# Queries and keys copied straight from SBUF to SBUF, one transfer a slot, instead of through DRAM

### What is the reference?

```python
h = tok(x)                                  # (64, 250, 192): spectrum, mel, log, dct, projection
q = split_heads(layernorm(h) @ wq.T + bq)   # 12 heads of 16
k = split_heads(layernorm(h) @ wk.T + bk)
v = split_heads(layernorm(h) @ wv.T + bv)
logits = einsum('bhtd,bhsd->bhts', q, k) / sqrt(16)      # causal
h = h + (softmax(logits) @ v merged) @ wo.T
h = h + ffn(layernorm(h))                   # quantised, table lookup of 64 codes
```

### Which lines change?

The copy in DRAM is gone. Each of the six slots of queries and of keys is written by its own transfer from the part in SBUF, 64 pieces of 500 bytes into 16 partitions by 4 heads: twelve transfers a group in place of eight. The six slots of the first part are started when that part is ready, then the four of the second and the two of the third. All of them stand at the ticks where the stores stood, and so does the wait for the logits of two rows before. The parts may be overwritten when the copies of the row before have landed; before, when the stores had.

```diff
-KEPT_FIRST = (slice(0, 2, 1), slice(0, 3, 2))
-KEPT_REST = (slice(2, 4, 1), slice(1, 4, 2))
-COPIES = (((0, 3, 0), (1, 3, 3)), ((0, 4, 0), (1, 2, 4)))
+COPIED = (((0, 1, 3), (2, 4), (5,)), ((0, 2, 5), (1, 4), (3,)))
 SP_STORE = (19, 29, 61)
-SP_LOAD = (43, 61, 67)
-        GROUP_STORES = 16 * 4
-        GROUP_LOADS = 16 * 4
+        GROUP_COPIES = 16 * 2 * SLOTS
-            def keep_parts(G):
...
-            def bring_copies(G):
+            def copy_parts(G):
                 r, g = divmod(G, GROUPS)
                 p = r % 2
-                sp.wait_ge(parts_out[g], GROUP_STORES * (r + 1))
+                sp.wait_ge(part0_ready, G + 1)
                 if r >= 2:
                     sp.wait_ge(logits_done, HEADS * (r - 2) + GROUP * (g + 1))
-                for side, dst in enumerate((queries[p], keys[p])):
-                    for first, count, at in COPIES[side]:
-                        sp.dma_start(
...
+                for part, ready in enumerate((part0_ready, part1_ready, part2_ready)):
+                    if part:
+                        sp.wait_ge(ready, G + 1)
+                    for side, dst in enumerate((queries[p], keys[p])):
+                        for slot in COPIED[side][part]:
+                            sp.dma_start(
+                                dst[slot * HD:(slot + 1) * HD, g * GROUP:(g + 1) * GROUP, :],
+                                parts[g][side * 64:(side + 1) * 64, part, :]
+                            ).then_inc(copies_in[p][g], 16)
             for t in range(END):
                 for g, due in enumerate(SP_STORE):
                     for r in rows_due(t, due, FRONT_AT):
-                        keep_parts(r * GROUPS + g)
-                for g, due in enumerate(SP_LOAD):
-                    for r in rows_due(t, due, FRONT_AT):
-                        bring_copies(r * GROUPS + g)
+                        copy_parts(r * GROUPS + g)
                 for r in rows_due(t, SP_RESULT, BACK_AT):
                     store(r)
...
             # scores(n), on TensorE
-                    pe.wait_ge(copies_in[p][h // GROUP], GROUP_LOADS * (r // 2 + 1))
+                    pe.wait_ge(copies_in[p][h // GROUP], GROUP_COPIES * (r // 2 + 1))
...
             # part0(r, g), on ScalarE
-                    act.wait_ge(parts_out[g], GROUP_STORES * r)
+                    act.wait_ge(copies_in[(r - 1) % 2][g], GROUP_COPIES * ((r - 1) // 2 + 1))
```

More of the change, by code:

```diff
@@ L60 @@
 SLOTS = 6
-KEPT = 4
-KEPT_FIRST = (slice(0, 2, 1), slice(0, 3, 2))
-KEPT_REST = (slice(2, 4, 1), slice(1, 4, 2))
-COPIES = (((0, 3, 0), (1, 3, 3)), ((0, 4, 0), (1, 2, 4)))
+COPIED = (((0, 1, 3), (2, 4), (5,)), ((0, 2, 5), (1, 4), (3,)))
 KQ_ROWS = SLOTS * HD
@@ L292, in audio_tower @@
         left = [sb(f"left{p}", [128, NT]) for p in range(2)]
-        parts_kept = [nc.dram_tensor(f"parts_kept{g}", (2, KEPT, 64, NT), BF16,
-                                     kind="Internal").ap() for g in range(GROUPS)]
         queries, keys = ([sb(f"{name}{p}", [128, HEADS, NT], BF16) for p in range(2)]
@@ L378, in audio_tower @@
         part2_ready = sem("part2_ready")
-        parts_out = [sem(f"parts_out{g}") for g in range(GROUPS)]
         copies_in = [[sem(f"copies_in{p}_{g}") for g in range(GROUPS)] for p in range(2)]
```

### Where does the old version spend its time?

How to read it: one execution, slowest core, us unless ns; L and a number is a source line. 1 busy time by engine, 2 the same in 40 slices (tenths; PEclk the granted TensorE clock), 3 DMA queues, 4 the chain that set the end, 5 groups by cost and what they waited for, 6 DMA issues and landing times.

```text
span 218.9 us, 4898 instructions; the slowest of 8 cores (209.4 to 218.9 us)
## 1 busy us (share of the span) xinstructions
PE 184.2 (84%) x1520; PEld 137.8 (63%) x1520; DVE 135.3 (62%) x605; ACT 112.3 (51%) x282; POOL 81.1 (37%) x214
## 2 busy tenths in 40 slices
PE   7698785994997899798799889988998999977680
PEld 2363663782865687676568667857786876755450
DVE  5603991335355778768756986698597696354640
ACT  2031743354358458577567756764765656643020
POOL 8602341144036237356504643643563333030300
PEclk9856998558599999999999999999999999999999
DMA  5792157535615555436666165635546630010101
GB/s 91 184 234 68 35 87 116 117 72 108 97 30 116 128 101 126 89 78 131 124 123 153 37 144 118 129 66 120 134 107 121 157 90 7 1 38 0 35 0 41
DMA packets 25436, 20.54 MB, mean 94 GB/s; under 512 B 16972, under 2 KB 25089, under 8 KB 25409
## 3 DMA queue, kind: packets, MB, share of 16 engines
q1 hardware_dynamic: 24487, 19.87, 43.0%
q10 hardware_dynamic: 922, 0.34, 0.9%
HBM read 12.37 MB, written 7.68 MB: 92 GB/s over the span
## 4 chain that ended last, share of the span: by engine, by line
PE 40%; DMA 17%; DVE 13%; SPq 8%; issue 7%; POOL 7%; ACT 5%; ACTq 0%; POOLq 0%; DVEq 0%
DMA keys<-parts_kept 7%; DMA queries<-shift_rows 6%; PE back_ps L788 4%; SPq L517 4%; DVE score_ps L1336 3%; PE back_ps L822 3%; DVE x L1379 3%; PE mix_ps L634 2%; PE front_ps L659 2%; PE mix_ps L746 2%; PE score_ps L679 2%; PE logits_ps L715 2%; PE mix_ps L744 2%; PE logits_ps L623 2%; SPq L504 2%
## 5 line engine op out<-in xcount | busy, mean ns | idle before, releaser
L1336 DVE CUSTOM_DVE_ANT_0 score_ps<-score_ps,later_keys 125x125 f32<-125x125 f32 x192 | 63.2, 376 | 33.3 <-PE score_ps L680 32.8
L1032 ACT ACTIVATE probs<-logits_ps 125x375 f32<-125x375 f32 x96 | 44.7, 486 | 16.4 <-PE logits_ps L719 11.8
L679 PE MATMUL score_ps<-keys,queries 96*125 96x250 bf16 x96 | 28.5, 299 | 5.9 <-DMA keys<-parts_kept 4.7
L715 PE MATMUL logits_ps<-later_keys_t,ident_b 125*125 125x250 bf16 x96 | 27.7, 288 | 5.0 <-DMA queries<-shift_rows 3.0
L1336 DVE DVE_READ_ACCUMULATOR2_ANT peak<- 125x1 f32 x192 | 26.9, 140 | 0.0
L717 PE MATMUL logits_ps<-queries,keys 99*125 99x250 bf16 x96 | 26.6, 277 | 0.0
L1154 POOL CAST shift_parts<-peak 125x8 bf16<-125x8 f32 x24 | 4.6, 192 | 52.6 <-DVE peak L1336 52.6
L1136 POOL TENSOR_TENSOR left<-whole,parts 128x250 f32<-128x250 f32 x24 | 16.0, 666 | 19.3 <-ACT parts L996 19.3
L679 PEld LDWEIGHTS score_ps<-keys,queries 96*125 96x125 bf16 x96 | 13.9, 144 | 13.8 <-DMA keys<-parts_kept 6.5
L680 PE MATMUL score_ps<-keys,queries 96*125 96x125 bf16 x96 | 21.8, 228 | 0.0
L719 PE MATMUL logits_ps<-queries,keys 99*125 99x125 bf16 x96 | 21.2, 221 | 0.0
(11 more groups left out here) (157 smaller groups left out, 388.4 us busy)
## 6 DMA issues: line engine op xcount, KB each, us to landing
parts_kept<-parts SPq DMA_DIRECT2D x96, 62.5 KB, 3.5
queries<-parts_kept SPq DMA_DIRECT2D x48, 93.8 KB, 3.3
keys<-parts_kept SPq DMA_DIRECT2D x24, 125.0 KB, 3.3
keys<-parts_kept SPq DMA_DIRECT2D x24, 62.5 KB, 3.1
out<-result SPq DMA_DIRECT2D x7, 187.5 KB
w_i<-in_w_t SPq DMA_DIRECT2D x2, 576.0 KB, 8.8
frames<-in_frames SPq DMA_DIRECT2D x8, 97.7 KB
queries<-shift_rows ACTq DMA_DIRECT2D x24, 5.9 KB
```

What stands on the lines that cost most here:

```text
L679: mm(bank[:, TB:TRI], q_rows[:, TB:NT], k_rows, start=True, stop=True)
L715: mm(bank[:, 0:NT], ident_b[0:TB, 0:TB], later_keys_t[:], start=True, stop=False, skip_group_check=True)
L1032: nc.scalar.activation(probs[G % 2][:, j, :], logits_ps[0:TB, m % 2, 0:TRI], ACT.Exp, scale=HD ** -0.5).then_inc(exp_done, 1)
L1336: last = v.tensor_tensor_reduce(bank[:, keys_of], bank[:, keys_of], later_keys[:, NT - width:NT], 1.0, 2 * MASKED, ALU.add, ALU.max, peak[ ...
```

### What were the times without the change?

| | |
|---|---|
| time, median of 3 runs | 221.99 us (220.39 to 222.5) |
| time of the profiled execution | 220.75 us |
| its span on the slowest core (core 4) | 218.9 us |
| spans of the 8 cores | 209.4 to 218.9 us |
| PE / DVE / ACT / POOL busy | 84% / 62% / 51% / 37% |
| share of the chain that ended last: PE, DMA, DVE, sync queue (SPq) | 40%, 17%, 13%, 8% |
| DMA on that chain: keys<-parts_kept | 7% |

### What happened to the run time?

Change in run time: +19.4%.

The changed kernel takes 265.66 us (median of 4 runs, 263.89 to 268.02) against 221.74 us (220.39 to 222.5): ratio 1.194, 95% interval 1.179 to 1.209. It is 44 us slower. Some executions, of any kernel here, run at a lower granted clock on one or both halves of the chip and take a few per cent longer; medians and ranges are over all executions, and each ratio is over the others alone.

What follows compares the result with a forecast made beforehand. The sync queue's starts were taken as the bound: from 23.5 us, 153 us of starts plus 10 us of waits end the copies near 187 us, 12 us later; less slack and 4 us, about 8 us slower: 230 us, range 216 to 244.

Steps and rivals of the forecast that it cites:

- the side: Whole kernel: slower by over 1%, chance 0.62; within 1% 0.12, faster by over 1% 0.26.
- the cause: Sync queue, which starts every copy in program order: four more starts a group fill its whole stretch of 151 us.
- The price of a start: Sync queue: a direct copy costs a load's 0.53 us; twelve make 6.4 us a group, 24 groups 153 us.
- The wait for the logits in the queue: Sync queue: copies wait for the logits of two rows before, at an earlier place; 10 us of waits left.
- The hop saved: First row: without store then load, the first matmul of the scores starts about 4 us earlier; later rows mostly hide it.
- The slack of the last row: Last row: copies end 12 us later; less some slack and the first row's 4 us, about 8 us slower.
- The other side: Sync queue: an SBUF to SBUF start costs only 0.4 us, 24 groups 115 us, 218 us in all; faster 0.26.

### Why was the prediction wrong?

The prediction was 230 us, with a range of 216 to 244; the kernel takes 265.66 us. It had the side and the cause right and the size wrong by more than a factor of five: 8 us slower foretold, 44 us measured.

**The main cause.** The number of starts in the one sync queue sets the time. A direct copy holds that queue for a median of 0.594 us, 0.685 us with the gaps and the slower ones; twelve for each of the 24 groups of four heads fill it without a break from 24.0 to 221.3 us, 197 us, where the eight starts a group of the kernel before ended at 174.6 us. With four of the twelve left out, and all else of the change kept, the kernel took 214.50 us (on a chip where the kernel before took 216.93 us); with two left out 235.97 us; with all twelve it takes 265.66 us. The kernel before, still through DRAM but with its four loads a group cut into eight, so also twelve starts, took 245.01 us, on a chip where uncut it took 226.79 us.

**The price of a start: the step that failed.** I put a direct copy at the price of a load from DRAM, 0.53 us, because a copy and the larger load both have 64 pieces, and came to 153 us for 288 starts. They took 197.3 us. The term was 44 us short, more than the 36 us by which the whole time was missed. The 0.53 us was the average of two pairs of loads from one stretch: it left out the 0.05 to 0.1 us between the pairs and the starts that are stretched (up to 2.0 us). At 0.594 us and a gap of 0.05 us, 288 starts are 185 us; the stretched ones and the somewhat longer gaps add the other 12 us. Nor did the number of pieces order the loads: in the trace of the kernel before the loads of 64 pieces took a median of 0.49 us and those of 32 pieces 0.58 us. The nearer comparison was the stores of the same kernel, which like the direct copy read the parts in SBUF in pieces of 500 bytes and cost 0.61 us. Loads cost less on the whole, and had other pieces: the cut loads, with 2000 bytes a piece, took a median of 0.42 us.

**The wait for the logits in the queue.** I added 10 us of waits at the head of the queue, for the logits that last read a buffer. The trace of the changed kernel shows none: with a full queue the starts are always later than what they would wait for. This term was 10 us too high and hid a part of the error.

**The hop saved.** I counted 4 us for the missing hop in the first row. A copy does land after 2.0 us, against 3.5 us for a store and then a load. But the twelve starts of the first group last until 31.7 us, and TensorE comes to the first scores at 37.6 us, against 37.2 us before. Before, it had waited 2.2 us there for the copy; now it doesn't wait, but the matmuls that stand ahead in its program end later. Between 20 and 31 us its granted clock was 0.50 (1.2 GHz) on this core and 1.00 (2.4 GHz) on the core of before, so the two can't be set side by side. Over all eight cores, which in both kernels have either clock there, the first scores begin at 33.4 to 38.9 us before and at 35.4 to 38.7 us after. The gain did not show.

**The slack of the last row.** I let 12 us of delay shrink to 8 by the hop and some slack behind the last copy. On the slowest cores there is next to none: the last copy starts 46.7 us later and the span is 45.7 us longer. Over all cores the scores, softmax and feed-forward behind the last copy took 44.3 to 47.5 us before and 41.0 to 43.3 us after, so a few us of slack exist, but they are small beside a delay of 47 us.

**The rivals.** That the transfers got worse is ruled out by the traces: the queue's share of the DMA engines fell from 43.0% to 19.1%, and the time to landing from 3.5 us for a store alone to 2.0 us. That the later release of the parts costs the time looked strong, as ScalarE waits 40.0 us for copies; with two sets of buffers for the parts that wait went, TensorE's scores waited 40.5 us in its place, and the kernel took 264.09 us. TensorE's lower clock (0.82 in the middle stretch against 1.00) comes with its idle time, 34 us against 12 us; as the sync queue is full from the first copy to the last on every core, and waits for nothing that TensorE makes, the clock can't be what sets that stretch. Behind the last copy it was 0.91, against 0.99, and yet that stretch did not grow (43.3 against 44.3 us).

**The other side.** I had said that a start might cost 0.4 us, for a time of 218 us. It doesn't in this form; but the direct path itself is sound. With eight direct starts a group the kernel is as fast as the one before (214.50 against 216.93 us on that chip), but it then leaves out two of the six products of parts.

### What carries over to other kernels?

Count the starts of a queue as you count the work of an engine: number times price, gaps included, against the stretch in which they have to fit, and take the price from starts with the same source and piece size, over the whole trace. A change that cuts the traffic (here from 19.87 to 13.73 MB in the queue) can lose when it takes more transfers to do it. What would help is fewer, merged transfers, or starts put where the engine has nothing urgent next to them; neither was tried here. The Trainium skill, page "DMA: Bandwidth & Descriptors", section "Issuing engines are not separate DMA queues", says that starting transfers from several engines saves only the sequencer's time, usually small next to the transfer. Here one start of 0.59 us is under a third of the 2.0 us to landing, but the starts come one behind the other and the transfers overlap, so their sum, 197 us, was the kernel's limit; and with four starts a group moved to ScalarE the kernel took 270.79 us; by its trace they held up the exponentials there.

### What did the runs show of the hardware?

- In a full queue a start cost 0.66 to 0.69 us, gaps included, and the core whose queue ended last was the one that ended last, on all eight cores of the changed kernel.
- The price of a start depends on the transfer, with the same instruction and queue: medians of 0.42 us (DRAM to SBUF, 2000 bytes a piece, 16 or 32 pieces), 0.59 us (SBUF to SBUF, 500 bytes, 64 pieces) and 0.61 us (SBUF to DRAM, 500 bytes, 128 pieces). What in it counts, the side read or the size or number of pieces, was not told apart; the loads of the kernel before, 0.49 us with 64 pieces of 2000 bytes and 0.58 us with 32, show that it isn't the number of pieces alone. Some starts take 1 to 2 us, in every kernel; what stretches them is open.
- A start from ScalarE takes its place in the program: 0.62 us each, and ScalarE's next exponential came 3.5 us after the work before it, with four of them and one more start between.
- Single cores of the kernel with four slots, whose matmuls of queries and keys have 64 or 67 rows in place of 96 or 99, fell from a granted clock of 1.00 to 0.50 (1.2 GHz) for 40 us and more; others with the same work stayed at 1.00. Before it fell, TensorE was 97% busy on one of them (38.9 of 40 us) and 90% on the other (32.5 of 36 us). With matmuls of 96 and 99 rows and TensorE 92% busy (95.8 of 104 us) the kernel with eight starts had no such core, in five runs. Why single cores fall is open: the form of the matmuls and the busy share were not varied apart.
